# The last block's output of a mixer and LSTM kernel on VectorE and ScalarE instead of GpSimd

**Profiler page.** How to read it: one execution, slowest core, us unless ns; L and a number is a source line. 1 busy time by engine, 2 the same in 40 slices (tenths; PEclk the granted TensorE clock), 3 DMA queues, 4 the chain that set the end, 5 groups by cost and what they waited for, 6 DMA issues and landing times.

```text
span 3943.7 us, 182462 instructions
## 1 busy us (share of the span) xinstructions
PE 3857.5 (98%) x74624; PEld 2739.7 (69%) x74624; DVE 3023.9 (77%) x15235; ACT 1748.7 (44%) x8338; POOL 274.1 (7%) x283
## 2 busy tenths in 40 slices
PE   6999999999999999999999999999999999999998
PEld 3677777777777777777777777777777777777775
DVE  6577777777777777777777777777777777777776
ACT  0144444444444444444444444444444444444443
POOL 1000000000000000000000000000000000000001
PEclk8999999999999999999999999999999999999999
DMA  9411111111111101111111111111111111111111
GB/s 362 152 27 28 31 32 30 30 27 32 28 31 32 30 24 32 30 30 32 30 27 30 30 32 30 30 30 28 28 32 33 27 32 27 28 31 32 30 30 29
DMA packets 139945, 162.41 MB, mean 41 GB/s; under 512 B 24248, under 2 KB 94904, under 8 KB 137968
## 3 DMA queue, kind: packets, MB, share of 16 engines
q1 hardware_dynamic: 138384, 149.57, 14.1%
q10 hardware_dynamic: 704, 1.12, 0.1%
q0 software_dynamic: 32, 0.07, 0.0%
HBM read 65.13 MB, written 17.30 MB: 21 GB/s over the span
## 4 chain that ended last, share of the span: by engine, by line
PE 86%; DVE 5%; ACT 4%; issue 1%; POOL 0%; SPq 0%; ACTq 0%; DMA 0%; POOLq 0%; DVEq 0%
PE bank L869 47%; PE bank L858 23%; PE bank L799 6%; PE bank L830 6%; DVE zt L1048 2%; ACT bank L953 2%; PE bank L804 1%; PE bank L835 1%; ACT gt L967 1%; DVE z L1054 1%; DVE arena L1082 1%; DVE parts L1060 1%; ACT os L972 1%; DVE h_st L1090 1%; PE bank L785 0%
## 5 line engine op out<-in xcount | busy, mean ns | idle before, releaser
L869 PE MATMUL bank<-wh_hi,h_st 128*32 128x256 f16 x32768 | 1866.2, 274 | 21.0 <-DVE h_st L1090 4.0
L869 PE MATMUL bank<-wh_lo,h_st 128*32 128x256 f16 x32768 | 1856.3, 273 | 4.6 <-issue 4.6
L967 ACT ACTIVATE gt<-z 128x64 f32<-128x64 f32 x2048 | 514.0, 251 | 2024.5 <-DVE z L1054 2024.5
L1048 DVE STREAM_TRANSPOSE zt<-bank 128x256 f32<-128x256 f32 x2048 | 922.5, 450 | 351.2 <-PE bank L869 347.9
L858 PE MATMUL bank<-wx_m,arena 128*128 128x512 f32 x2056 | 1155.7, 644 | 0.0
L869 PEld LDWEIGHTS bank<-wh_hi,h_st 128*32 128x32 f16 x32768 | 870.7, 96 | 307.8 <-DVE h_st L1090 210.2
L953 ACT ACTIVATE bank<-arena,turn_mask 128x256 f32<-128x256 f32 x2050 | 945.3, 461 | 45.9 <-DVE arena L1136 45.9
L869 PEld LDWEIGHTS bank<-wh_lo,h_st 128*32 128x32 f16 x32768 | 879.1, 97 | 13.2
L1060 DVE SCALAR_TENSOR_TENSOR parts<-gt 128x32 f32<-128x32 f32 x2048 | 395.0, 193 | 244.1 <-ACT gt L967 244.1
L1054 DVE TENSOR_TENSOR z<-zt 128x64 f32<-128x64 f32 x2048 | 457.4, 223 | 35.2
L1075 DVE TENSOR_TENSOR h_st<-os,tc 128x16 f16<-128x16 f32 x2048 | 357.1, 174 | 161.2 <-ACT tc L978 161.2
(11 more groups left out here) (126 smaller groups left out, 1482.3 us busy)
## 6 DMA issues: line engine op xcount, KB each, us to landing
arena<-arena SPq DMA_DIRECT2D x1040, 64.0 KB, 2.0
arena<-in_L_cond_W_dram SPq DMA_DIRECT2D x16, 2048.0 KB, 13.3
arena<-in_x_dram SPq DMA_DIRECT2D x144, 128.0 KB, 3.2
out_dram<-arena SPq DMA_DIRECT2D x264, 64.0 KB, 1.7
wx_m<-in_L_cond_Wh_dram SPq DMA_DIRECT2D x4, 1024.0 KB, 15.3
arena<-in_L_cond_Wx_dram SPq DMA_DIRECT2D x4, 1024.0 KB, 9.9
arena<-in_L_cond_b_dram ACTq DMA_DIRECT2D x1, 1024.0 KB, 5.6
arena<-in_L_cond_W_dram SPq DMA_DIRECT2D x1, 1024.0 KB, 8.3
```

The costliest lines, as they stand in the source:

```text
L869: mm = nc.tensor.matmul(z_bank[n_half][32 * q:32 * q + 4 * NB, 0:256], h_st[:, parity, kb, :], wh_v[part][:, kb, :, q, 64 * n_half:64 * n_ ...
L967: nc.scalar.activation(gt[half][:, 0:8, :], z[half][:], ACT.Tanh, scale=gate_s).then_inc(gt_ok[half], 1)
L1048: nc.vector.transpose(zt[half][:].rearrange("p a b -> p (a b)"), z_bank[half][:, 0:256]).then_inc(zt_ok[half], 1)
```

**Old kernel.**

| | us |
|---|---|
| Time, median of 3 runs | 3943.57 (3942.65 to 3944.64) |
| The profiled execution's own time | 3946.02 |
| Its span | 3943.7 |
| PE busy | 3857.5 (98%) |
| DVE busy | 3023.9 (77%) |
| ACT busy | 1748.7 (44%) |
| POOL busy | 274.1 (7%) |

**Task.**

```python
x = x + _L0_cond_ref(x, cond_1024, ...)      # low-rank mixer, conditioned on cond_1024
x = x + _L1_cond_ref(x, cond_1024, Wx, Wh, b)
# _L0: mid = gelu(x @ base_down + (x @ a2) @ b2);  out = x + mid @ base_up.T + a1 (b1 . mid)
# _L1: an LSTM over T, with h0 = cond_1024:
#   z = xz_t + prev_h @ Wh;  i, f, o = sigmoid;  g = tanh
#   next_c = f * prev_c + i * g;  next_h = o * tanh(next_c)
```

**Modification.** The last block's output gets buffers of its own. VectorE adds x to h for the four parts into y_last, then turns the four parts into y_end; ScalarE scales each half of y_end in place; SyncE stores the first half, ScalarE's queue the second. GpSimd's and VectorE's former instructions behind the loop are gone. Blocks 0 to 30 are as before.

```diff
+        y_last = take(P, KC, 2 * P)
+        y_end = [take(P, D) for _ in range(TT)]
...
+        def store_end(engine, tt):
+
+            for q in range(KC):
+                engine.dma_start(out_v[NBLK - 1, q, :, BPT * tt:BPT * (tt + 1)],
+                                 y_end[tt][32 * q:32 * q + 32].rearrange("p (b j) -> p b j", b=BPT)).then_inc(st_end[tt], 16)
...
             # sync
-                for tt in range(TT):
-                    store_y(NBLK, tt)
+                sp.wait_ge(end_ok, 1)
+                store_end(sp, 0)
...
-                sp.wait_ge(st_y, 16 * NB * (NBLK + 1))
+                sp.wait_ge(st_y, 16 * NB * NBLK)
+                sp.wait_ge(st_end[0], 16 * KC)
...
             # gpsimd, behind the loop
-                for i in range(KC):
-                    y_sum(NBLK, 0, i, NBLK * TB)
-                    y_scale(NBLK, i)
...
             # scalar, behind the loop
+                for tt in range(TT):
+                    act.wait_ge(end_turned, 2 * tt + 2)
+                    nc.scalar.activation(y_end[tt], y_end[tt], ACT.Copy, scale=1.0 / H_SCALE).then_inc(end_ok, 1)
+                act.wait_ge(end_ok, 2)
+                store_end(act, 1)
+                act.wait_ge(st_end[1], 16 * KC)
...
             # vector, behind the loop
+                for half in range(2):
+                    dve.wait_ge(h32_ok[half], NBLK * TB)
                 for i in range(KC):
-                    turn_y(NBLK, i)
+                    nc.vector.tensor_tensor(
+                        y_last[:, i].rearrange("p (b c t) -> p b c t", b=2, c=KC),
+                        hs[:, TB:2 * TB, :, 2 * i:2 * i + 2].rearrange("p t c b -> p b c t"),
+                        x2s[:, (XS - 1) * KC:XS * KC, :].rearrange("p c (t b) -> p b c t", b=NB)[:, 2 * i:2 * i + 2],
+                        ALU.add).then_inc(sum_ok, 1)
+                for i in range(KC):
+                    dve.wait_ge(sum_ok, i + 1)
+                    nc.vector.transpose(
+                        y_end[i // 2][:, 2 * P * (i % 2):2 * P * (i % 2 + 1)].rearrange("p (b r c) -> p b c r", b=2, c=KC),
+                        y_last[:, i].rearrange("p (b c t) -> p b c t", b=2, c=KC)).then_inc(end_turned, 1)
```

More of the change, by code:

```diff
@@ L658, in lowrank_mixer_then_lstm @@
         st_y = sem("st_y")
+        sum_ok = sem("sum_ok")
+        end_turned = sem("end_turned")
+        end_ok = sem("end_ok")
+        st_end = pair("st_end")
         z_bank = banks[0:2]
```

**Forecast.** It took the chain behind the last step as what the change shortens: sums, transposes, scale and store make 9.7 us plus some 0.1 where 15.3 stood, giving 3938.1; allowing for overlap and loop exit, it predicted 3937.8 us, range 3935.6 to 3940.3.

**Outcome.** About level: a run takes 0.17% less time than it did.

| | before | changed |
|---|---|---|
| Time, median of 18 runs, us | 3943.27 (3941.44 to 3944.97) | 3936.85 (3934.78 to 3938.67) |
| Profiled execution's own time | 3946.02 | 3937.96 |
| Its span | 3943.7 | 3935.0 |
| Last step instruction of VectorE ends | 3928.42 | 3926.43 |
| From there to the end of the span (the tail) | 15.28 | 8.57 |

The ratio of the times is 0.9983, interval 0.9977 to 0.9989: 6.4 us less, 0.16%.

The account below looks back on a forecast made before the run.

Parts of the forecast that it names:

- the tail behind the last step: Behind the last recurrence step: the only place the change acts, 15.3 us falling to 9.7 plus some 0.1.
- way to a slower kernel: In the loops: changed programs disturb 1,024 steps by 10 ns each, 10 us against 5.7 saved, about 3948; slower had chance 0.03.
- The sum: New tail from 3928.42: 4 x 0.636 + 4 x 0.633 + 0.75 + 3.87 = 9.7 us, plus some 0.1.
- start of the first sum behind the last step: Between VectorE's last step instruction and its first sum: some 0.1 us for handing over, perhaps 1 to 2 more.
- leaving the loop: VectorE leaves its loop and starts new code on the path, which could cost 1 to 2 us.
- four sums on VectorE: First in the new tail: four sums back to back into their own buffers, 0.636 us each.
- four transposes, counted from the end of the sums: On VectorE behind the four sums: four transposes at 0.633 us each.
- second scale, with its hand-over: ScalarE's scale of the second half behind the transposes: 512 elements, estimated at 0.75 us.
- store and end of the program: End of the tail: four store issues, the landing and the program's end, 3.87 us as before.
- the case in which VectorE's sums would be as slow as GpSimd's 1.09 us: In the tail's four sums: at 1.09 us each the end would come at about 3939.9.
- overlap and cheaper sums: Among VectorE's tail instructions: neighbours overlapping a little and cheaper sums could give back up to 1.3 us.
- the first half beside it: In the tail: the first half's scale and store run beside the second's and set nothing.

**Why the prediction was right.**

**The cause.** The kernel became 6.4 us faster (3943.27 to 3936.85) because the work behind the last recurrence step became shorter by 6.7 us: from VectorE's last step instruction to the end there were 15.28 us, now there are 8.57. Two causes make that up: the rounds in series over one buffer are gone, and quicker engines do the sums and scales. A second queue for the stores has its part in the first of them (see below). Before, four parts of the output went one after the other through one buffer on two engines (GpSimd sums, GpSimd scales, VectorE turns), 2.88 us a round, nothing overlapping. With GpSimd kept for sums and scales but given a buffer for each part, the tail is 11.73 us: the serial buffer cost 3.55 there. GpSimd's own work is 1.87 us a part in that run (7.49 for four); the rest of a round, 0.63 for VectorE's transpose and some 0.4 for handing over that neighbours in a row don't need, no longer holds it. The other 3.16 came with VectorE for the sums and ScalarE for the scales. The two causes share part of the gain: taken in the other order, VectorE and ScalarE with one shared buffer have a tail of 9.72, so the engines bring 5.56 and the buffers the last 1.15.

**Where it acts.** The prediction said that only the tail behind the last step would change. It did: time less tail is 3927.99 for the kernel before and 3928.28 for the changed one. Its way to a slower kernel, programs changed behind the loops that disturb the loops by 10 ns a step, would have shown there as 10 us; no kernel shows more than 1.5.

**The sum.** The prediction added up a new tail of 9.7 us and 0.1 of hand-overs; 8.57 were measured, so the tail became 1.2 us shorter than the sum had it. Term by term:

| step | in the prediction | measured |
|---|---|---|
| start of the first sum behind the last step | 0.1, perhaps 1 to 2 more for leaving the loop | 0.08 |
| four sums on VectorE | 4 x 0.636 = 2.54 | 2.27 |
| four transposes, counted from the end of the sums | 4 x 0.633 = 2.53 | 1.91 |
| second scale, with its hand-over | 0.75 | 0.66 |
| store and end of the program | 3.87 | 3.65 |

The mis-sized terms are the sums and transposes, 0.89 us of the 1.2: the profile's duration of one instruction was taken as its price in a row, while independent neighbours start before the one ahead has ended. The durations themselves were right, 631 and 612 ns; the case in which VectorE's sums would be as slow as GpSimd's 1.09 us did not come. With VectorE's four sums put through one buffer, so that each instruction waits for the one before, a round of sum and transpose takes 1.34 us, four of them 5.4 us from the last step to the last transpose's end, and the tail 9.72 us. The predicted sum nearly describes that kernel: its rounds take 0.2 us more than predicted, its scale and store 0.3 less.

That the forecast of 3937.8 came within 1 us of 3936.85 is partly luck. The prediction allowed up to 1.3 us for overlap and cheaper sums together, and set against it 1 to 2 us for leaving the loop, a price for which it had no row. The overlap came, the loop's cost didn't.

The Trainium skill bears on the overlap: Perfetto Trace Analysis, section Optimizing Scalar/DVE Operations, puts VectorE's data-access overhead for each instruction at about 60 ns on SBUF and says that the profiled latency is about twice this, because the half for the write acknowledgement overlaps with the next instruction. The trace agrees that neighbours overlap, and by more: by some 85 ns for a sum (631 ns, 0.55 us from start to start) and some 150 for a transpose (612 ns, 0.46 us). The Trainium skill, VectorE: DVE Perf Modes, section The DRAIN you can't avoid, says of copies that a semaphore after each costs nothing extra. For copies no run here shows it. The changed kernel raises a semaphore after each sum and transpose too, and they overlap all the same; what cost 1.1 us over eight instructions, in the run with one buffer, is that each waits for the one just ahead.

**The second queue.** The prediction priced the stores by the four issues of the last half and put the first half beside it. That holds only because the second half has a queue of its own: with all eight issues on SyncE's queue the tail was 0.98 us longer, for the first four hold a queue for 1.8 us and the second half is scaled 0.9 us after the first. With one queue the changed kernel's 9.55 is little better than the 9.72 of one shared buffer on VectorE: the 1.15 us that VectorE's separate buffers bring come almost only together with the second queue. Where the halves finish further apart a second queue should bring nothing, though no run tried it: with the shared buffer on VectorE the first four issues end at 3931.68, before the second scale ends at 3932.54. The Trainium skill, DMA: Bandwidth & Descriptors, section Issuing engines are not separate DMA queues, says that issuing from several engines saves only the sequencer's time to issue. The trace agrees, and at the very end of a kernel that time is on the path.

**The size.** 6.4 us of 3,943 is 0.16%, because the change touches what happens once, not what happens 1,024 times. With the store and the end of the program at 3.65 us, no shortening of the 15.28 us tail could have brought more than 11.6 us.

**What to carry to other kernels.**

What a loop hides for every block but the last is paid in full once behind it: there, look at the chain for shared buffers and slow engines, give each part its own buffer, and where the stores of two halves fall due closer together than one queue can issue them, let two queues issue them. Price independent instructions in a row on one engine by the distance of their starts in a trace, and by the full duration and a small hand-over only where each waits for the one before. And where a buffer's reuse is blamed, ask how many engines the chain crosses: sharing one buffer cost 3.55 us across GpSimd and VectorE, and 1.15 us within VectorE.

**What was not expected of the hardware.**

Leaving a long loop and starting new code behind it cost VectorE 0.08 us in the trace of the changed kernel, and 0.09 in the two others whose sums are VectorE's, where 1 to 2 us had been feared. GpSimd's sum of the same operands takes 1.05 us in a row (4.23 for four, by spans that are rough on that engine) where VectorE's takes 0.55. The Trainium skill, GPSIMD Engine Reference, section Engine selection, gives about twice VectorE's time for operations of two inputs, and the trace agrees: 1.05 / 0.55 = 1.9.
